# TensorE's steady turns written out, and a new interleaving of the phases on all engines

## The edit

TensorE's thirteen loop turns become plain instructions with constant semaphore values: `WRITTEN_OUT` holds the thirteen passes, made by the function that also makes `BEFORE` and `AFTER`, and TensorE goes through `WRITTEN_OUT + AFTER`. ScalarE, VectorE, GpSimd and SyncE keep their loops. The five strings of `TURNS` are replaced. The instructions and the order within each stream are the same; how the streams are interleaved on each engine is new. Where a stream has no phase on an engine, its letters there do nothing (i on TensorE, for one).

```diff
--- before.py
+++ after.py
@@ -107,21 +107,21 @@
 INPUTS = ["ctx_norm", "x_norm", "ctx_hat", "x_hat", "ctx_exp", "ctx_elu"]
 
 TURNS = {
-    "PE": "hlxhxhhllhhllhllhlxxxhhlhlhlhhhllhlhlxlxhlhhlhhhhllhhhhxhhhhhhxxxhxhhxhhhhxhhhhhhhhhhhhhxhhhhhhh"
-          "xhhhhhhhhhxhhhhhhhhhxhhhhhhhhhxhhhhhhhhhxhhhhhhhhhhhhhhhhhhhhxxxhhhhhhhxxxhhhhhhhhhxhhhhhhhhhhhh"
-          "hhxxxhhhhhhxhhhhhxxxxxhhhxhhhhhhhhhhhhxxxhhhxxhxlliiiiii",
-    "ACT": "hxhhlhhllllllhhhlhllhhhhxxxxlllhhhlllhhhhxllhhhhhhhhxhxxxxxhhhhhhhhxiiiiihhhhhhhhxhhhhhhhhxhhhhh"
-          "hhhhxhhhhhhhhhhhhxhhhhhhxhhhhhhhhhxhhhhhhhhhhhhhhhhhhhhhhhhhhhxxxxhhhhhhhhhhhhxxxhhhhhhhhhhhhhhh"
-          "hhhhhxxxxhhhhxhhhhhhhxxxxxhhhhhhhhhhhhhxxxxhhhxxxhhlllli",
-    "DVE": "xxxhhhxlllllllllhhhhlllillhhhhlllhhhhlxxlihhhhhhhhlllxhhhhxxixhhhhhhhhhhhhxxhhxhhihhhhhhhhhhhhhh"
-          "hhhhhhhhhhhhxxxhhhhhhhhhxhhhhhhhhhhhhhhhhhhxxxhhhhhhhhhxhhhhhhhhxhhhhhhhhhxhxhhhhhhhhxhxxhhhhhhh"
-          "hxhxhhhhhhhhhhhhhhhhhxxxxxxxxxiihhhhhhhxhhhhhhhhhhhxxxhx",
-    "POOL": "xxxlllllllllllllllllllllxxxxxixixxxxxxxxxxxxxxxxxxxxxxxxxxxxxxxxxiiiihhhhhhhhhhhhhhhhhhhhhhhhhhh"
-          "hhhhhhhhhhhhhhhhhhhhhhhhhhhhhhhhhhhhhhhhhhhhhhhhhhhhhhhhhhhhhhhhhhhhhhhhhhhhhhhhhhhhhhhhhhhhhhhh"
-          "hhhhhhhhhhhhhhhhhhhhhhhhhhhhhhhhhhhhhhhhhhhhhhhhhhhhhhxl",
-    "SP": "lllllllxxxxxxxhhhhhhhhhhhhhhhhhhhhhhhhhhhhhhhhhhhhhhhhxxxxxhhhhxhhhhhhhhhhhhhhhhhhhhhhhhhhhhhhhh"
-          "hhhhhhhhhhhhhhhhhhhhhhhhhhhhhhxxxhhhhhhhhhxhhhhhhhhhhhhhhhhhhhhhhhhhhhhhhhhhhhhhhhhhhhhxxxxxxxxx"
-          "xxxxxxxxxxxxxxxxhhhhhhhhhhhhhhhhhhxllllllllllllllliiiiii",
+    "PE": "iiiiiihxlhhxxxllhlhllhhllhxlhlhllhhxhhlhhllxhhhlhlhhllhhlllhhhhxxxhhhhhhxhxhxhhhhhhxhhhhhhhhhhhx"
+          "hhhhhhhhhxhhhhhhhhhxhhhhhhhhhxhhhhhhhhhxhhhhhhhxxxhhhhhhhhhhhhhhhhhxhhhhhhhhhhhhxxhhhhhhxhxxxhhh"
+          "hhhhhhhhhhhhhxhhhhhxhhhhhxxxxxhhhxxxhhhhhhhhhhhhxhhxxhxh",
+    "ACT": "iiiihxxxxhhllllhhhhllllhxlhhhlllhxhhhllhlllhhhhhhhxlllllhhhhhhhhhhhhhiixxxxxhhhxhhhhxhhhhhhhhhhh"
+          "hxhhhhhhhhhxhhhhhhhhhhhxhhhhhhhxhhhhhhhhhxxxxhhhhhhhhhhhhhhhhhhhhhhhhhhhxxhhhhhhhhhhhhhhxxxxxhhh"
+          "hhhhhhhhhhhhhhhxhhhhxxxxxhhhhxxxxhhhhhhhhhhhhhhhhxxhhhxx",
+    "DVE": "lllxhhxhhhhxxxlllllllilhhhhxllhhhhhhhhilllllhhhhlllhhhhlxxxhhhhhhxxhhhhhhhhxhhxxxhhhhhhhhhhhhhhh"
+          "hhhhhhhhhhhxhhhhhhhhhxxxhhhhhhhhhhhhhhhhhhhhhhxxhhhhhhhhhxhhhhhhhhhhhhhhxhhhhxhhhhhxxhhhhxxhhhhh"
+          "hhhhxxxhhhhhhhhhhhhhhhhhhhhxxxxxxhhhhhhxxxiiihhhhhxhxxhi",
+    "POOL": "llllllllllxxhhhhhhhhhhhhhhhhhhhhhhhhhhhhhhhhhhhhhhhhhhhhhhhhhhhhhhhhhhhhhhhhhhhhhhhhhhhhhhhhhhhh"
+          "hhhhhhhhhhhhhhhhhhhhhhhhhhhhhhhhhhhhhhhhhhhhhhhhhhhhhhhhhhhhhhhhhhhhhhhhhhhhhhhhhhhhhhhhhhhhhxxx"
+          "llllllllllllxxxxxxixxxxxxxxxiiiixxxxxxxxxxxxxxxxxxxxxxxi",
+    "SP": "iiiiiillllllxxxxxhhhhhhhhhhhhhhhhhhhhhhhhhhhhhhhhhhhhllllllllllllllllxxxxxxhhhxhhhhhhhhhhhhxxxhh"
+          "hhhhhhhhhhhhhhhhhhhhhhhhhhhhhhhhhhxxxxxxxxxxxxxxxxxxxhhhhhhhhhhhhhhhhhhhhhhhhhhhhhhhhhhhhhhhhhhh"
+          "hhhhhhhhhhhhhhhhhhhhhhhhhhhhhhhhhhhhhhhhhhhhhhhxxxxxxxxx",
 }
 
 
@@ -266,6 +266,7 @@
         done = dict.fromkeys(SERIES, 0)
         BEFORE = passes_of((-2, -1, 0), done)
         at_loop = dict(done)
+        WRITTEN_OUT = passes_of(range(1, steps - 2), dict(at_loop))
         for series in SERIES:
             done[series] += TURNS_OF_LOOP * len(series)
         AFTER = passes_of(range(steps - 2, steps + 1), done)
@@ -1489,9 +1490,7 @@
                     pe.wait_ge(s_experts, experts_in)
                     pe.wait_ge(s_split, 2)
                 go(r)
-            with pe.Fori(0, TURNS_OF_LOOP) as it:
-                go(pass_in_loop(it, Values(pe, it)))
-            for r in AFTER:
+            for r in WRITTEN_OUT + AFTER:
                 go(r)
```

## What the kernel has to compute

```python
x = L0(ctx, x)   # layernorms; cross attention, 1 head, keys and values from ctx;
                 # 128 -> 4 -> 128 with exact gelu; self attention, 1 head; skip
x = L1(x, ctx)   # linear attention with elu features; layernorm
x = L2(x, ctx)   # self attention, then cross attention to ctx, 16 heads of 8;
                 # mixture of 8 experts 128 -> 512 -> 128, exact gelu, top 2 by router
x = L3(x, ctx)   # causal self attention, cross attention to ctx, 16 heads of 8;
                 # feed-forward 128 -> 512 -> 128 with relu; layernorms between

# in L2, every expert is computed for every token, then two are picked:
h1 = gelu(einsum('nd,efd->enf', hf, fc1_w) + fc1_b[:, None, :])
eo = einsum('enf,edf->end', h1, fc2_w) + fc2_b[:, None, :]
mixed = (eo[idx, arange(N)[:, None], :] * gates[..., None]).sum(axis=1)
```

## The kernel as it stood

| | |
|---|---|
| time, median of 3 runs | 2893.44 us (2888.07 to 2897.74) |
| the profiled execution's own time | 2895.61 us |
| its span | 2893.7 us |
| granted TensorE clock, mean | 0.925 |
| instructions in the profile | 72843 |
| DMA packets of the instruction queue q8 | 261, 4.28 MB |

### Its profile

The page is one execution under the profiler, slowest core; times in us unless marked ns, Lnnn a source line. Parts: engine busy times, 40 slices in busy tenths (PEclk is TensorE's granted clock), DMA queues, the critical chain, the costliest instruction groups (busy, mean ns, idle before and its releaser), DMA issues. The chain is left out here.

```text
span 2893.7 us, 72843 instructions
## 1 busy us (share of the span) xinstructions
PE 2450.4 (85%) x28224; PEld 1706.0 (59%) x28224; DVE 1572.3 (54%) x4577; ACT 1590.1 (55%) x2443; POOL 558.9 (19%) x726
## 2 busy tenths in 40 slices
PE   3647889898989889898989989898988989898975
PEld 2434656575756656575656657575665657564643
DVE  3253546656474656656474655647375665635232
ACT  1325555656666665656665655656556565644442
POOL 3111112221222222221122222121122222121111
PEclk9568889999999999999999999998999999997976
DMA  2100011101010111111020110101011110110000
GB/s 110 33 16 19 16 34 28 33 19 32 23 43 23 28 35 32 28 23 32 23 43 23 28 33 23 32 21 41 23 30 36 28 33 19 32 28 17 17 20 16
DMA packets 103791, 84.85 MB, mean 29 GB/s; under 512 B 15000, under 2 KB 102681, under 8 KB 102937
## 3 DMA queue, kind: packets, MB, share of 16 engines
q1 hardware_dynamic: 103449, 79.91, 11.8%
HBM read 14.21 MB, written 4.19 MB: 6 GB/s over the span
## 5 line engine op out<-in xcount | busy, mean ns | idle before, releaser
L977 DVE TENSOR_REDUCE smax<-by_query_banks 128x8 f32<-128x616 f32 (+1 forms) x512 | 516.1, 1008 | 304.9 <-PE by_query_banks L1293 302.5
L763 ACT ACTIVATE probs<-by_key_banks 77x1024 f32<-77x1024 f32 (+1 forms) x512 | 518.7, 1013 | 216.1 <-PE by_key_banks L1315 213.9
L1230 PEld LDWEIGHTS by_key_banks<-moe_w,hid 128*128 128x128 f32 x4096 | 478.2, 192 | 21.0 <-issue 7.2
L1230 PE MATMUL by_key_banks<-moe_w,hid 128*128 128x128 f32 x4096 | 483.4, 275 | 0.0
L745 ACT ACTIVATE hid<-by_query_banks,cols 128x512 f32<-128x512 f32 x512 | 337.5, 687 | 260.4 <-PE by_query_banks L1221 258.9
L1363 PE MATMUL weighed_bank<-probs,values 128*32 128x128 f32 x8192 | 356.3, 296 | 3.1 <-ACT probs L763 2.2
L1293 PE MATMUL by_query_banks<-k_int,q_int 32*128 32x128 f16 (+1 forms) x4096 | 197.4, 219 | 143.4 <-DVE smax L977 100.8
L1293 PEld LDWEIGHTS by_query_banks<-k_int,q_int 32*128 32x128 f16 x4096 | 117.6, 98 | 311.8 <-issue 203.5
L1363 PEld LDWEIGHTS weighed_bank<-probs,values 128*32 128x32 f32 x8192 | 206.8, 115 | 92.6 <-issue 40.7
L1219 PE MATMUL by_query_banks<-moe_hi,moe_w_hi 128*128 128x512 f16 x512 | 199.6, 390 | 60.9 <-issue 45.1
L1315 PE MATMUL by_key_banks<-q_int,k_int 32*128 32x128 f16 x4096 | 218.1, 229 | 6.3 <-ACT probs L763 6.0
(11 more groups left out here) (232 smaller groups left out, 3897.9 us busy)
## 6 DMA issues: line engine op xcount, KB each, us to landing
q_int<-q_nat SPq DMA_DIRECT2D x256, 128.0 KB, 2.7
k_int<-k_nat SPq DMA_DIRECT2D x128, 128.0 KB, 2.7
k_int<-k_nat SPq DMA_DIRECT2D x128, 77.0 KB, 2.3
x_tok<-in_x SPq DMA_DIRECT2D x17, 256.0 KB, 3.0
q_int<-m_sb SPq DMA_DIRECT2D x256, 4.0 KB
out<-res SPq DMA_DIRECT2D x16, 256.0 KB, 2.3
ctx_tok<-in_ctx SPq DMA_DIRECT2D x17, 154.0 KB
hid<-in_moe_w SPq DMA_DIRECT2D x1, 2048.0 KB
```

What stands on the lines that cost most here:

```text
L763: act.activation(probs[h % 2][0:nk], by_key[0:nk], ACT.Exp, scale=DH ** -0.5)\
L977: dve.tensor_reduce(smax[h // 2 % 2][:, pair, :], scores, AX.X, ALU.max, negate=True)\
L1230: last = pe.matmul(B[e % 2][:, seq_tok(b)], hidden[e % 2][:, c, seq_tok(b)], moe_w2[:, e, c, :], start=(c == 0), stop=(c == CHUNKS - 1))
```

## Timing with the edit

Faster: a run takes 2.4% less time than it did.

The changed kernel takes 2822.16 us (2820.42 to 2825.62), the kernel before 2892.85 us: a ratio of 0.9757 (95% interval 0.9738 to 0.9776), 71 us less. The profiled execution took 2823.18 us, at a mean granted clock of 0.923 (0.925 before).

The account below looks back on a forecast made before the run. The prediction took TensorE, busy 85% of the span, to bound the kernel. From 2893 us it took 52 for the loop's returns, added 12 for ScalarE work that shows, and took 15 for the new order: 2838 us, range 2798 to 2868.

Parts of the forecast that it names:

- 4.3 us per return: At each return of TensorE's loop: a 3.0 us pause plus 1.3 us of low clock, 52 us for twelve.
- The rival: TensorE's long straight program fetched too slowly while other engines' loops refetch: 5 us per turn back, 2905 us; slower, chance 0.07.
- The 12 us that were to be given back: At the turn's start, ScalarE's table load and first Gelu, hidden behind TensorE's pause, would show: about 1 us per turn.
- The low clock behind the returns: In the 4 us behind each return, clock 0.61 against 0.99 later: some 1.3 us more per return.
- 15 us forecast: Gain given to the new order of the engines' lists, through TensorE's dependency waits on VectorE and ScalarE.
- short chains within a phase: Said of most of TensorE's dependency waits on VectorE and ScalarE; the new order was given 15 us.
- the two terms for the other idle time: In TensorE's steady turns: 12 us given back by ScalarE's work showing, 15 us gained by the new order.

## Afterwards

### Why the prediction came near, and which steps missed

**The main cause: the loop's return on TensorE.** TensorE bounds the kernel (85% busy before, 87% after), and each of the twelve returns of its loop stopped it: twelve stops of 3.0 us before the turn's first expert matmul (36.3 us), and a granted clock of 0.50 to 0.67 in the 4 us behind ten of them. With the turns written out the stops are gone, and the clock is 1.00 at the start of every turn. With seven turns in the loop and six written out, the turns that end in a return take 163.6 us and the others 159.2: 4.4 us per return, 53 us for twelve, of 71 measured. The prediction took 4.3 us per return from the pause and the clock, 52 us; that held. The two parts taken apart give the same order of weight: TensorE written out with the old interleaving took 2853.4 us (35 us less than before), the new interleaving with the loop kept 2869.4 (19 us less).

In the thirteen steady turns, TensorE's time divides like this (us; the pauses are the "issue" stops at the returns, and the clock works on the busy time):

| | length | busy | pauses | other idle time |
|---|---|---|---|---|
| before | 2132.8 | 1909.0 | 36.3 | 187.6 |
| TensorE written out only | 2105.0 | 1913.4 | 0 | 191.6 |
| new interleaving only, loop kept | 2109.3 | 1908.7 | 39.1 | 161.5 |
| both (the change) | 2059.6 | 1897.0 | 0 | 162.6 |

The loop sets the pauses, and the interleaving sets the other idle time, nearly independently of each other.

What stops TensorE at a return the traces don't name; they show what goes with it. The instruction queue moved 261 packets and 4.28 MB with twelve returns, 244 and 4.00 with six, 227 and 3.72 without any: with every return, about 47 KB more are fetched (0.56 MB / 12), though the program without the loop is longer. The Trainium skill's page "Runtime: NRT & Kernel Launch", section "Instruction fetch mechanics", says that a taken branch out of the window of fetched instructions has to wait for its target to be fetched by DMA, and that straight code is streamed ahead. The trace agrees: extra bytes and a stop at each return, and neither in the straight turns.

**The rival, that the long program would be fetched too slowly, fell.** No "issue" stop ahead of the expert matmuls is left in the thirteen straight turns, and where seven turns stayed in the loop, the straight ones behind them took less time than those of the loop.

**The 12 us that were to be given back at the turn's start did not come.** The prediction had ScalarE's table load and its first Gelu hide behind TensorE's pause. The table load does. The Gelu doesn't: it starts at 1229.92 us, behind the pause, and waits for TensorE's own matmul, which the pause holds up. With TensorE alone written out, the Gelu wait grew by 6.2 us over thirteen turns and that for a layout transfer by 4.9, others shrank, and 4.0 us came back in all. In the changed kernel the Gelu wait isn't there in the steady turns, and between the two kernels with the new interleaving 1.1 us came back (161.5 to 162.6).

**The low clock behind the returns (some 15 us in the sum) was about right, read from one return.** Two of the twelve had no low clock behind them. With the new interleaving, TensorE's busy time for the same 22,934 matmuls is 11.7 us less without the returns than with them; where one execution has both kinds of turn, a turn with a return has 1.1 us more. With the old interleaving this gain can't be read: the one traced execution is the slowest of its four, and its busy time is 4.4 us more than before. There the 20 us in which the experts give way to the heads ran at a clock of 0.57, for 0.74 before. Whether taking the returns out made these stretches slower, or this execution was a slow one, is open.

**The new interleaving was undersized: 15 us forecast, 19 measured with the loop kept (12 to 27 by the interval), and 31 behind straight turns** (2853.4 to 2822.2). The step that failed is that most dependency waits are "short chains within a phase", so that new lists would move little. TensorE's idle time outside the pauses fell by 25.0 us (187.6 to 162.6), and by as much with the loop kept. The largest rows fell little in sum: the waits for the maxima by 22 us (88.8 to 66.9), while those for the probabilities grew by 18. What went are smaller rows: the Gelu wait (11.6 us) and that for the exponentials of a layer's attention (6.9) are gone, and that for the heads' outputs fell from 24.3 to 16.7.

**This gain hangs on SyncE's list too, and little on GpSimd's.** With the old lists on GpSimd and SyncE and the new ones elsewhere the kernel took 2848.7 us, no better than with old lists everywhere. It has 16.1 us of waits for a query layout that SyncE issues behind a move of the maxima, and 10.0 us for the experts' sums on VectorE, late because four of its scalings take 3.45 us beside GpSimd's products in place of 1.41. With the old list on GpSimd alone it took 2829.9 us. By difference, SyncE's list is thus the larger part of this loss, GpSimd's a few us. How the gain over old lists everywhere divides among the engines isn't shown by it: with old lists everywhere these two waits are 8.6 us and none.

The sum was 2893 - 52 + 12 - 15 = 2838 us, 16 above the measured 2822 and inside the range. In the steady turns it forecast 36 of pauses and 16 of clock, less 12, and 15 for the lists, 55 us; the profiles have 36.3 of pauses, 11.9 of busy time and 25.0 of other idle time, 73. Of the two terms for the other idle time 3 us were to be left in all, and 25.0 were measured; that the clock gave 4 us less hides a little of it.

### What to carry to other kernels

Where the bounding engine's waits are put down to "issue" and their number is that of the loop's returns, write that engine's turns out: the pause and the low clock behind it are the price, and both can be read from two rows, the clock better behind several returns than behind one. Little had hidden behind the pause here (4 of 36.3 us came back). The waits between the engines are a matter of their own, and drawing all their lists anew together took 25 us of idle time off. In such lists a transfer behind a waiting move, or GpSimd's operations beside VectorE's, can hold up TensorE, though GpSimd is busy for only 19% of the span. Don't mix one engine's old list with the others' new ones and expect something in between: with one more old list the kernel went from 2849 to 3018 us.

### What the runs showed of the hardware that I had not expected

- VectorE's scaling of 128x128 float32 (`l_hat`, input and output in SBUF) takes 404 ns on average in the changed kernel, 757 before and 816 with the old list on GpSimd and the new ones elsewhere, with GpSimd's float32 product beside it. Before, then with the old list on GpSimd, then changed:

```profile
L840 DVE TENSOR_SCALAR l_hat<-p,layers_mean_var,layers_rstd 128x128 f32<-128x128 f32 x64 | 44.6, 757 | 24.4 <-POOL layers_rstd L532 24.4
```

```profile
L841 DVE TENSOR_SCALAR l_hat<-p,layers_mean_var,layers_rstd 128x128 f32<-128x128 f32 x64 | 48.4, 816 | 10.1 <-POOL layers_rstd L533 10.1
```

```profile
L841 DVE TENSOR_SCALAR l_hat<-p,layers_mean_var,layers_rstd 128x128 f32<-128x128 f32 x64 | 21.9, 404 | 10.2 <-POOL layers_rstd L533 10.2
```

  The Trainium skill's page "SBUF — State Buffer", section "Who interferes with whom", has VectorE and GpSimd share one pair of SBUF ports that goes wholly to whichever came first, and lists tensor_scalar among the operations that can take it. The trace agrees for VectorE, which is delayed; GpSimd's product beside it takes 1.27 us either way.
- The granted clock dips where the experts give way to the heads, in every steady turn before and in twelve of thirteen after: 0.74 over 20 us before, though TensorE is busy for 15.24 of them. The mean clock varies between executions of one program (0.915 to 0.936 with TensorE alone written out), and the times stand in its order, 30 us apart.
- Waits can cost more than their length: with VectorE's list put back to the old one beside GpSimd's and SyncE's (2849 to 3018 us), TensorE had 59 us more idle time and 98 us more busy time for the same matmuls. It isn't always so: the new interleaving with the loop kept has 23.3 us less idle time than before, and the same busy time.
